# Value projection interleaved with the first two units' maxima, its copy moved to ScalarE and its bias to GpSimd

## The diff under test

Only the first six value tiles are made before the maxima. The other 26 follow one by one behind the maxima chunks of units 0 and 1, sixteen in unit 0 and ten in unit 1. ScalarE copies every value tile out of PSUM without a bias. The bias of the values is added on GpSimd in the instruction that makes a unit's `v_unit`, 128 times in all, as a tensor_tensor in place of a copy. The bias of the router scores is one more VectorE instruction. The choice of experts moves behind the maxima of unit 1, the rank products behind the first maxima chunk of unit 2, and their copy ahead of that unit's third.

```diff
+V_FIRST = 6
...
-            for kt in range(TILES):
+            for kt in range(V_FIRST):
                 value_tile(kt)
...
+            def rank_tokens():
+                pe.wait_ge(one_hot_ready, 1)
+                oh = one_hot[:, :, :].rearrange("p t e -> p (t e)")
+                nc.tensor.matmul(pv[:, 0:KT * N_EXPERTS], before[:, :], oh, start=True, stop=True)
+                nc.tensor.matmul(pv[:, KT * N_EXPERTS:], ones[:, :], oh, start=True, stop=True).then_inc(ranks_ready, 1)
...
                     if maxima:
                         max_scores(s, t, j)
+                    if not exp and j % 2 and V_FIRST + CHUNKS * t + j // 2 < TILES:
+                        value_tile(V_FIRST + CHUNKS * t + j // 2)
+                    if isinstance(s, int) and s == 0 and j == 1:
+                        rank_tokens()
...
             step(-1, 0, exp=False, prev=False)
 
-            pe.wait_ge(one_hot_ready, 1)
-            oh = one_hot[:, :, :].rearrange("p t e -> p (t e)")
-            nc.tensor.matmul(pv[:, 0:KT * N_EXPERTS], before[:, :], oh, start=True, stop=True)
-            nc.tensor.matmul(pv[:, KT * N_EXPERTS:], ones[:, :], oh, start=True, stop=True).then_inc(ranks_ready, 1)
+            step(-1, 1, exp=False, prev=False)
             pe.wait_ge(v_copied, TILES)
-            step(-1, 1, exp=False, prev=False)
             step(0, 0, prev=False)
...
+            for kt in range(TILES):
+                act.wait_ge(v_ready, kt + 1)
+                b = st[:, kt % STBUFS, :]
+                nc.scalar.activation(v_all[:, :, kt, :], b[:, 0:E].rearrange("p (h d) -> p h d", h=H), ACT.Copy)
+                nc.scalar.activation(scores[:, kt, :], b[:, E:E + N_EXPERTS], ACT.Copy).then_inc(v_copied, 1)
...
-            dve.wait_ge(w_loaded, W_LOADS * 16)
-            for kt in range(TILES):
-                dve.wait_ge(v_ready, kt + 1)
-                b = st[:, kt % STBUFS, :]
-                nc.vector.tensor_tensor(v_all[:, :, kt, :], b[:, 0:E].rearrange("p (h d) -> p h d", h=H),
-                                        bvr_sb[:, 0:E].rearrange("p (h d) -> p h d", h=H), ALU.add)
-                nc.vector.tensor_tensor(scores[:, kt, :], b[:, E:E + N_EXPERTS], bvr_sb[:, E:E + N_EXPERTS], ALU.add).then_inc(v_copied, 1)
...
+            def choose_experts():
+                dve.wait_ge(w_loaded, W_LOADS * 16)
+                dve.wait_ge(v_copied, TILES)
+                chained(nc.vector.tensor_tensor(scores[:, :, :], scores[:, :, :], over_rows(bvr_sb[:, E:E + N_EXPERTS], KT), ALU.add))
...
+            def copy_ranks():
+                dve.wait_ge(ranks_ready, 1)
+                nc.vector.tensor_copy(ranks[:, :, :, :].rearrange("p a t e -> p (a t e)"), pv[:, :]).then_inc(ranks_copied, 1)
...
             step(-1, 0, sums=False)
-            dve.wait_ge(ranks_ready, 1)
-            nc.vector.tensor_copy(ranks[:, :, :, :].rearrange("p a t e -> p (a t e)"), pv[:, :]).then_inc(ranks_copied, 1)
             step(-1, 1, sums=False)
-            dve.wait_ge(ranks_copied, 1)
-            step(0, 0, sums=False, between={6: sum_tiles})
+            choose_experts()
+            step(0, 0, sums=False, between={2: copy_ranks, 6: sum_tiles})
             step(0, 1, between={3: count_blocks, 10: place_tokens})
...
             def values(u, to):
 
+                if isinstance(u, int) and u == 0:
+                    pool.wait_ge(v_copied, TILES)
                 wait_alone(pool, pv_done, NBATCH * (u - 1), pool_turns)
-                nc.gpsimd.tensor_copy(v_unit[:, to, :, 0:D], v_all[:, bass.ds((u >> 3) & 15, 1), :, :].rearrange("p h k d -> p (h k) d")).then_inc(v_unit_ready, 1)
+                head = u >> 3 if isinstance(u, int) else (u >> 3) & 15
+                nc.gpsimd.tensor_tensor(v_unit[:, to, :, 0:D], v_all[:, bass.ds(head, 1), :, :].rearrange("p h k d -> p (h k) d"),
+                                        bvr_sb[:, bass.ds(head * D, D)].unsqueeze(1).to_broadcast([P, KT, D]),
+                                        ALU.add).then_inc(v_unit_ready, 1)
...
-            pool.wait_ge(v_copied, TILES)
             step(-1, 1, sums=False)
```

More of the change, by code:

```diff
@@ L802, in over_rows @@
                 return a.unsqueeze(1).to_broadcast([P, n, N_EXPERTS])
[L805 to L810, removed]
+            def choose_experts():
+                dve.wait_ge(w_loaded, W_LOADS * 16)
+                dve.wait_ge(v_copied, TILES)
+                chained(nc.vector.tensor_tensor(scores[:, :, :], scores[:, :, :], over_rows(bvr_sb[:, E:E + N_EXPERTS], KT), ALU.add))
+                chained(nc.vector.tensor_reduce(top[:, :], scores[:, :, :], axis=X_AXIS, op=ALU.max))
+                chained(nc.vector.tensor_tensor(scan[:, 0, :, :], scores[:, :, :], over_experts(top[:, :]), ALU.is_equal))
+                chained(nc.vector.tensor_tensor(scan[:, 1, :, :], scan[:, 0, :, :], over_rows(first_wins, KT), ALU.mult))
+                chained(nc.vector.tensor_reduce(top[:, :], scan[:, 1, :, :], axis=X_AXIS, op=ALU.max))
+                nc.vector.tensor_tensor(one_hot[:, :, :], over_rows(first_wins, KT), over_experts(top[:, :]), ALU.is_equal).then_inc(one_hot_ready, 1)
+            def copy_ranks():
+                dve.wait_ge(ranks_ready, 1)
+                nc.vector.tensor_copy(ranks[:, :, :, :].rearrange("p a t e -> p (a t e)"), pv[:, :]).then_inc(ranks_copied, 1)
             def max_chunk(u, t, c):
@@ L842, in sum_tiles @@
             def sum_tiles():
+                dve.wait_ge(ranks_copied, 1)
                 rank, total = ranks[:, 0, :, :], ranks[:, 1, :, :]
```

## What the kernel has to compute

```python
# x: (1, 4096, 256), 16 heads of 16 columns, 8 experts
xn = layernorm(x)
qkv = xn @ Wqkv + bqkv                      # v is one third of it
attn = softmax(q @ k.T / sqrt(16))          # per head, over 4096 keys
out = concat(attn @ v) @ Wout + bout
scores = xn @ wr + br                       # router: 8 columns per token
expert = argmax(scores)                     # one of 8 experts per token
y = gelu(xn @ w1[expert] + b1[expert]) @ w2[expert] + b2[expert]
return x + out + y
```

## Where the time went without the edit

| | |
|---|---|
| time, median of 3 runs | 2993.77 us (2991.33 to 2995.56) |
| profiled execution's own time | 2989.75 us |
| its span | 2987.9 us |
| PE (TensorE) busy | 2891.8 us (97%) |
| DVE (VectorE) busy | 2553.6 us (85%) |
| ACT (ScalarE) busy | 2377.5 us (80%) |
| POOL (GpSimd) busy | 628.7 us (21%) |

### Profiler output for the unedited kernel

One profiled execution on the slowest core, in us unless ns is written; L12 is line 12 of the kernel. 1 busy time (PEld: TensorE's weight loads), 2 busy tenths in 40 slices (PEclk: granted clock), 3 DMA queues, 4 the chain that ended last, 5 costly groups with the idle time before them and its releaser, 6 DMA issues.

```text
span 2987.9 us, 98091 instructions
## 1 busy us (share of the span) xinstructions
PE 2891.8 (97%) x26610; PEld 1162.4 (39%) x26610; DVE 2553.6 (85%) x2663; ACT 2377.5 (80%) x4498; POOL 628.7 (21%) x1576
## 2 busy tenths in 40 slices
PE   6989999999999999999999999999999999999998
PEld 3413333333333333333333333333333333278887
DVE  5689999999999999999999999999999999421111
ACT  5259999999999999999899999999999999912222
POOL 0012222222222222222111111111111111124443
PEclk9879999999999999999999999999999999999999
DMA  6313333333333333333333333333333323265554
GB/s 196 84 34 58 59 63 63 63 63 63 63 63 63 63 63 63 63 63 60 58 62 63 63 63 63 63 63 63 63 63 63 62 60 64 66 230 211 200 204 146
DMA packets 311452, 246.63 MB, mean 83 GB/s; under 512 B 249841, under 2 KB 286967, under 8 KB 293239
## 3 DMA queue, kind: packets, MB, share of 16 engines
q1 hardware_dynamic: 303770, 229.91, 34.4%
q0 software_dynamic: 7648, 16.29, 1.7%
HBM read 186.77 MB, written 27.04 MB: 72 GB/s over the span
## 4 chain that ended last, share of the span: by engine, by line
PE 46%; DVE 30%; issue 12%; POOL 5%; SPq 4%; POOLq 1%; DMA 1%; DVEq 0%; ACT 0%; ACTq 0%
DVE chunk_max L814 28%; PE pv L530 15%; PE st L503 14%; PE ring L613 5%; PE st L624 5%; PE ring L512 2%; PE ring L473 2%; SPq L353 2%; POOL v_unit L947 2%; PE ring L589 1%; PE st L446 1%; DMA o_in<-pv_sb 1%; POOLq L63 1%; SPq L377 1%; SPq L337 1%
## 5 line engine op out<-in xcount | busy, mean ns | idle before, releaser
L693 ACT ACTIVATE big<-st 128x512 f32<-128x512 f32 x4096 | 2191.7, 599 | 273.8 <-PE st L503 187.0
L814 DVE TENSOR_REDUCE chunk_max<-ring 128x1 f32<-128x1024 f32 x2048 | 2362.0, 1213 | 19.6 <-PE ring L512 8.0
L512 PE MATMUL ring<-keys,queries 48*128 48x512 f16 x4096 | 1306.2, 394 | 17.5 <-DVE chunk_max L814 15.4
L530 PE MATMUL pv<-big,v_unit 128*32 128x256 f32 x16384 | 1287.6, 392 | 30.0 <-POOL v_unit L947 28.7
L503 PE MATMUL st<-queries,keys 51*128 51x512 f16 x4096 | 1265.5, 382 | 5.1 <-ACT big L693 0.5
L503 PEld LDWEIGHTS st<-queries,keys 51*128 51x128 f16 x4096 | 312.5, 93 | 913.7 <-issue 864.1
L530 PEld LDWEIGHTS pv<-big,v_unit 128*32 128x32 f32 x16384 | 340.0, 108 | 684.3 <-issue 675.0
L512 PEld LDWEIGHTS ring<-keys,queries 48*128 48x128 f16 x4096 | 389.8, 111 | 102.8 <-issue 59.0
L974 POOL TENSOR_TENSOR o_pairs<-o_in 128x256 f32<-128x256 f32 x128 | 93.6, 731 | 1317.5 <-DMA o_in<-pv_sb 1317.5
L713 ACT ACTIVATE big<-ring,b_sb 128x256 f32<-128x256 f32 x184 | 77.1, 471 | 241.2 <-PE ring L613 241.2
L613 PE MATMUL ring<-v_unit,v_all 128*128 128x256 f32 x736 | 162.8, 379 | 0.5 <-DVE x_sb L908 0.5
(11 more groups left out here) (97 smaller groups left out, 789.9 us busy)
## 6 DMA issues: line engine op xcount, KB each, us to landing
keys<-k_parts SPq DMA_DIRECT2D x256, 256.0 KB
v_all<-w SPq DMA_DIRECT2D x46, 1024.0 KB, 6.1
keys<-k_parts SPq DMA_DIRECT2D x256, 128.0 KB
o_in<-pv_sb SPq DMA_DIRECT2D x1024, 32.0 KB, 2.1
queries<-q_parts SPq DMA_DIRECT2D x256, 32.0 KB
queries<-max_parts SPq DMA_DIRECT2D x384, 1.0 KB
x_sb<-x SPq DMA_DIRECT2D x4, 1024.0 KB, 9.5
xn_rows<-wide SPq DMA_DIRECT2D x4, 1024.0 KB, 4.6
```

Of the source, the lines that this page charges most:

```text
L512: ins = nc.tensor.matmul(ring[:, c % 2, half, :], queries[0:SPLIT_ROWS, t, qt:QB:QT], keys[0:SPLIT_ROWS, t, kc * KCHUNK + half * 512:kc * ...
L530: last = nc.tensor.matmul(pv[c:c + VCOL, lo:hi], v_unit[:, t, j, :], probs[:, j % PBUFS, lo:hi], start=(j < 4 and lo == 0), stop=(j >= KT ...
L693: nc.scalar.activation(probs[:, j % PBUFS, :], st[:, j % STBUFS, :], ACT.Exp, scale=0.25).then_inc(st_taken, 1)
L814: nc.vector.tensor_reduce(chunk_max[:, t, c // NKC, c % NKC:c % NKC + 1], ring[:, c % 2, :, :].rearrange("p a b -> p (a b)"), axis=X_AXIS, ...
```

## Timing with the edit

The edit cost 1.2% of the run time.

The changed kernel took 3027.41 us (median, 3022.23 to 3030.98), the kernel before 2992.69 us on the same chip: 1.0118 times as long, with a 95% interval of 1.0103 to 1.0132. The prediction was 2,985 us, between 2,977 and 2,994.

A forecast was written before the change was run, and what follows sets the result against it. Stages in a row, paced by TensorE's value tiles, then VectorE's maxima, in the mixed stage TensorE: a 20 us earlier start, less 5 for chunks, 3 for clock, 2 to 3 for moved work, leaves about 9; 2,985 us, between 2,977 and 2,994.

The forecast's parts named there:

- the clock's return: Mixed stage after the idle gap: full clock expected back within a few microseconds of unbroken float32 work, costing 3 us more.
- The gap and the fall: Before the first maxima: some 6 us without TensorE work while unit 0's loads arrive, after which TensorE's clock falls.
- that old drop: TensorE's half clock during the old kernel's maxima, which the prediction tied to an idle gap of 3.03 us.
- The strongest way to the other side: Mixed stage stays at half clock: 26 chunks take 72 us against 31, kernel about 3,018 us; slower had chance 0.12.
- The first maxima: Start of unit 0's maxima: put at about 106 us, when its keys and queries arrive, 20 us earlier.
- A mixed chunk at full clock: Maxima chunk with a value tile: TensorE sets the pace at 1.4 us instead of 1.18, giving back 5 us over 26.
- the forecast gain: Whole kernel: about 9 us left over from the earlier start; faster by over 0.2% with chance 0.72.
- The moved work: Bias add on scores and rank products holding back unit 2's second chunk: 2 to 3 us; longer values instruction has room.
- Steady units: Everything behind the changed stretch was to move forward unchanged, later units being made a unit ahead.

## Looking back

### Why the prediction was wrong

**The main cause.** The change takes 26 of 32 value tiles out of the work that TensorE did while the loads of the first unit's keys and queries were under way. TensorE then stands idle for 8.45 us, its granted clock falls from 1.00 to 0.50, and the stage of 26 maxima chunks with a value tile each runs at half clock to its end: 3.03 us a chunk. With the gap filled by useless float32 matmuls (in a loop) and nothing else changed, the clock is 1.00, a chunk takes 1.64 us, and the kernel takes 2989.4 us instead of 3027.4. Of the 38 us between them 36 are the slow chunks (26 times 1.39 us). That is more than the 34.7 us by which the change made the kernel slower.

**The failed step: the clock's return was put at 3 us.** The prediction said that the clock falls in the gap and returns after a few microseconds of unbroken float32 work. The gap and the fall were right, and so was the price for that kind of work: with the same useless float32 matmuls put behind the gap, 40 of them took 11.94 us instead of 8.90, 3.0 us more, and the mixed stage behind them ran at 1.00. But the stage that really follows the gap isn't unbroken float32 work. It alternates two 48-row float16 matmuls with four 128-row float32 ones, and in 79 us in which TensorE was never idle (20.00 of 20.00 us in three windows) the clock did not rise once. The same mix held 1.00 for 42 us when it entered at 1.00. Being fully busy did not bring the full clock back here. The rows before had already a hint: from 127 to 142.5 us the old kernel's float16 maxima ran at 0.50 with TensorE busy for 13.50 of 15.50 us. That stage was bound by VectorE, and half clock cost it nothing; the change put TensorE's work on the path of just that stage. The prediction put that old drop down to the gap of 3.03 us ahead of it. The gap isn't needed for it: with all 32 value tiles made first, the clock fell at 126 us in the same maxima, after no idle time longer than 0.89 us, with TensorE busy for 0.62 and 0.57 us of the last two microseconds.

The Trainium skill ("TensorE: Matmul & The Clock Gate", Part 1) says of the clock that "the default state is throttled, and activity releases the throttle". The run with float32 work behind the gap agrees, with the 3.0 us above; the changed kernel, 100% busy at 0.50 for 79 us, does not, if activity is taken as busy time. There the measurement decides.

**The strongest way to the other side was the one that came.** It was written as "the clock stays at half through the mixed stage", with 1.04 plus 1.74 us a chunk and 3,018 us in all. It measured 0.97 plus 2.06 us and 3027 us. The value tile was sized by twice its full-clock time in the old stage (2 times 0.87 us), and the chunk came out 0.25 us longer, 6.5 us over 26; the start ahead was 13 us, not 20. Its chance, 0.12 for slower, was far too small for a rival whose starting point, the clock at half after the wait for the loads, the forecast itself expected.

**The first maxima were put at 106 us, 20 us earlier than before, and came at 111.7, 13 us earlier.** Of the 5.7 us between forecast and result, 3.9 lie ahead of the change's stage: the loads of unit 0 were issued from 105.32 us on instead of 101.46, and the value tiles began at 97.7 us instead of 94.2, because TensorE's matmuls at 34 to 42 us took 3.5 us longer (28 transposes 5.63 us instead of 3.25), at a recorded clock of 0.50. That delay stood in the profiled executions of all four kernels with six tiles first and in none of the three others; nothing in the diff touches that stage, and why it went so stays open. The rest is the landing of the loads: the queries came 4.60 us after their issue. One more microsecond goes because VectorE's first maximum, at 112.74 us, follows TensorE's first chunk by that much, and the 20 us were reckoned against VectorE's at 125.98.

**A mixed chunk at full clock was put at 1.4 us, and measured 1.64.** That is 0.24 us times 26, another 6 us. The value tile alone went from 0.87 us in its old stage to 1.09 between maxima; why was not tried.

**So the forecast gain was not there even at full clock.** In the kernel with the gap filled by a loop, the maxima began 13.2 us earlier than before the change (112.8 against 126.0 us), 26 chunks of 1.64 instead of 1.18 us gave back 12, and the router's work in its new place 3, as below. That leaves a loss of about 2 us, where the prediction had a gain of 9; the first value product came 1.5 us later than before, and the median of 2989.4 us is not clearly faster (ratio 0.9989, 0.9977 to 1.0001). The clock turned a change worth nothing into a loss of 35 us.

**The moved work was right.** The bias on the scores and the later rank products were put at 2 to 3 us. With all 32 tiles made first and everything else of the change kept, VectorE's maxima began 3.0 us earlier, because they no longer waited for the choice of experts, and the first value product came at 170.1 us, as before at 170.2; so the work behind the maxima cost 3 us. In all the kernel took 2991.4 us, 1.0000 times the kernel before (0.9988 to 1.0013). GpSimd's values instruction doubled from 0.61 to 1.27 us, 128 times, and cost nothing that can be seen in that time.

**Steady units.** That everything behind moves unchanged held: 37.86 us per pair of units before, and the same in the changed kernel (negated maxima at 1001.96 and 1039.85 us, 37.89).

### What to carry to other kernels

Before moving work out of a stage, ask what it was covering: here the 26 tiles hid the loads of the first unit, and without them TensorE stood idle for 8.45 us. A drop of TensorE's clock is to be priced over the whole stage that follows, by what that stage's own rows show at half clock, and not by a short return to full clock that was expected of other work. Filler matmuls are a cheap test for it (here they gave back 38 us). Real work serves as well: with sixteen tiles first instead of six there was no gap and no drop ahead of the mixed chunks, and the kernel took 2987.1 us, 0.9989 times the kernel before (0.9978 to 1.0001). Neither of the two kernels is clearly faster than the one before: a stage that starts earlier gains only if its items don't become dearer by as much.

### What the runs showed of the hardware that was not expected

- The level of the clock in a stage depended on how the stage was entered. The same alternation of 48-row float16 and 128-row float32 matmuls, with TensorE 100% busy, stayed at 0.50 for 79 us after a gap and at 1.00 for 42 us without one, and ten value products of float32 alone, put behind the gap, brought the clock back at a cost of 3.0 us.
- The clock fell without a long gap. With all 32 value tiles first, TensorE went from float32 work without a break to maxima alone, for which it waited on VectorE 0.89 us at most at a time; the granted clock fell from 1.00 to 0.50 at 126 us.
- Where code lies seems to matter in a loop bound by TensorE and VectorE together. Both kernels with 40 filler matmuls written out ahead of the steady loop ran it at 38.04 to 38.05 us per pair of units; the five others, with the loop form of the same filler among them, ran it at 37.86 to 37.94, all at a clock of 1.00. Between the two forms of the filler lie 11.0 us in the medians, for work that is not in the loop at all. The longer program ahead of the loop goes with it in these seven kernels; by what mechanism wasn't tried.
- Records of the clock are perhaps not always complete. In the kernel with the filler written out, 28 transposes at 37 us took 5.46 us, as they did at a recorded 0.50 in the changed kernel (5.63 us), against 3.25 us before, while the granted clock in that stretch reads 1.00. That the clock was 0.50 there too is read from the durations and not shown otherwise. Durations of a known matmul are the cross-check.
